# Message weighting ahead of the one-hot in VectorE's order of a step

**Profile.** One profiled execution on the slowest core, in us unless ns is written; L12 is line 12 of the kernel. 1 busy time (PEld: TensorE's weight loads), 2 busy tenths in 40 slices (PEclk: granted clock), 3 DMA queues, 4 the chain that ended last, 5 costly groups with the idle time before them and its releaser, 6 DMA issues. The chain is left out here.

```text
span 1931.2 us, 26037 instructions
## 1 busy us (share of the span) xinstructions
PE 1511.5 (78%) x6004; PEld 1009.4 (52%) x6005; DVE 1526.0 (79%) x2782; ACT 955.1 (49%) x2180; POOL 1081.3 (56%) x1010
## 2 busy tenths in 40 slices
PE   1476977888787888787878787878885198999998
PEld 1365744555455545454545454545554056566676
DVE  6972528898788878888878888878988687998977
ACT  0231045565565656565656555656655254555542
POOL 2723264777676767676767676767740574221300
PEclk9987978999899989999989999989998599999999
DMA  8875034676666666666666666666753532222104
GB/s 227 148 206 186 23 113 146 227 246 225 200 225 221 223 210 228 217 228 222 222 209 229 216 228 217 227 209 228 242 202 106 183 104 84 66 66 66 34 17 136
DMA packets 152558, 338.37 MB, mean 175 GB/s; under 512 B 30292, under 2 KB 110580, under 8 KB 146048
## 3 DMA queue, kind: packets, MB, share of 16 engines
q0 software_dynamic: 42384, 121.60, 22.5%
q10 hardware_dynamic: 14064, 118.23, 16.3%
q1 hardware_dynamic: 96000, 97.42, 16.1%
HBM read 193.52 MB, written 142.83 MB: 174 GB/s over the span
## 5 line engine op out<-in xcount | busy, mean ns | idle before, releaser
L1492 POOL DMA_INDIRECT ring<-table_d,src_sb x800 | 867.9, 1085 | 400.7 <-issue 235.2
L1794 PE MATMUL bank<-ring,rS 128*128 128x264 f32 x1600 | 441.8, 418 | 126.3 <-DVE ring L1591 46.3
L1794 PEld LDWEIGHTS bank<-ring,rS 128*128 128x128 f32 x1600 | 304.0, 200 | 274.5 <-issue 157.0
L1680 ACT ACTIVATE ring<-bank 128x264 f32<-128x264 f32 x800 | 300.0, 392 | 178.8 <-PE bank L1794 155.8
L1591 DVE TENSOR_TENSOR ring<-ring,rS 128x1056 f32<-128x1056 f32 x200 | 251.2, 1256 | 1.4 <-ACT rS L1673 1.4
L2271 PE MATMUL bank<-ring,sde 128*128 128x256 f32 x800 | 183.7, 388 | 10.3 <-ACT sde L2210 10.3
L1330 DVE RECIPROCAL r<-r 128x256 f32<-128x256 f32 x104 | 182.0, 1750 | 2.3
L2257 PE MATMUL bank<-sde,ring 128*128 128x512 f32 (+1 forms) x416 | 176.4, 582 | 4.5 <-ACT sde L2210 3.4
L2271 PEld LDWEIGHTS bank<-ring,sde 128*128 128x128 f32 x800 | 154.7, 195 | 38.8 <-ACT sde L2210 12.2
L1280 DVE TENSOR_TENSOR r<-r 128x512 f32<-128x512 f32 x169 | 117.0, 692 | 64.2 <-ACT r L1177 32.2
L1580 DVE TENSOR_TENSOR rS<-iota_f,rank 128x512 f32<-128x512 f32 x200 | 138.0, 690 | 29.3 <-PE bank L1794 16.8
(11 more groups left out here) (390 smaller groups left out, 2331.9 us busy)
## 6 DMA issues: line engine op xcount, KB each, us to landing
sums_d<-ring ACTq DMA_DIRECT2D x50, 2176.0 KB, 8.4
rS<-rel_dst_d SPq DMA_DIRECT2D x50, 512.0 KB, 4.0
ring<-table_d,src_sb POOLq DMA_INDIRECT x800
table_d<-ring SPq DMA_DIRECT2D x13, 544.0 KB, 6.5
xn_d<-r SPq DMA_DIRECT2D x13, 512.0 KB, 5.9
r<-xn_d SPq DMA_DIRECT2D x13, 512.0 KB, 9.7
fx_d<-r ACTq DMA_DIRECT2D x13, 512.0 KB, 7.7
rS<-xn_d SPq DMA_DIRECT2D x12, 512.0 KB, 3.9
```

Of the source, the lines that this page charges most:

```text
L1492: g_.indirect_dma_start(out=rows[:, q, c, :], out_offset=None, in_=L["table_d"], in_offset=bass.IndirectOffsetOnAxis(ap=src_sb[:, t:t + 1] ...
L1680: act(rows[:, q, c, :].rearrange("p (h r) -> p h r", r=ROW)[:, :, 1:ROW], Z[z_of[q * NC + c]].rearrange("p (h r) -> p h r", h=H), ACT.Copy ...
L1794: mm(Z[z_of[n]], S[:, k % 2, e, :], rows[:, q, c, :].rearrange("p (h r) -> p h r", r=ROW)[:, :, 1:ROW], start=True, stop=True)\
```

**Timings so far.**

| | us |
|---|---|
| median of 3 runs | 1936.18 |
| lowest, highest | 1930.65, 1936.22 |
| the profiled execution, its time | 1932.93 |
| the profiled execution, its span | 1931.2 |
| VectorE busy | 1526.0 (79%) |
| TensorE busy | 1511.5 (78%) |
| GpSimd busy | 1081.3 (56%) |
| ScalarE busy | 955.1 (49%) |

**Reference program.**

```
xn = _layernorm(x, axis=-1)
x = x + gnn(xn, edge_index, ...) + mix(xn[None], ...)[0]
x = x + ffn(_layernorm(x, axis=-1)[None], ...)[0]
...
scores = leaky_relu(s_src[src] + s_dst[dst], negative_slope=0.2)
m = segment_max(scores, dst, num_segments=n)
e = exp(scores - m[dst])
denom = segment_sum(e, dst, num_segments=n)
msgs = hh[src] * (e / denom[dst])[:, :, None]
out = segment_sum(msgs, dst, num_segments=n).reshape(n, H * D)
```

**Change tried.** In VectorE's order the two calls of a quarter change places. The waits stand inside the two functions and move with them; the other engines' programs are the same. The first pair, ahead of the loop, stays as it was.

```diff
                         if k < 3 or before_end(i, q, 1):
+                            messages(i, q + (k + 1) // 4, (k + 1) % 4)
                             one_hot_sum(i, 4 * q + k + 1)
-                            messages(i, q + (k + 1) // 4, (k + 1) % 4)
```

**After the run.** Run time stayed within half a per cent, up by 0.49%.

| | kernel before | changed kernel |
|---|---|---|
| median of 20 runs | 1935.43 us | 1943.36 us |
| lowest, highest | 1925.51, 1941.21 us | 1931.17, 1951.36 us |
| the profiled execution, its span | 1931.2 us | 1948.7 us |
| granted clock of TensorE over that span | 0.929 | 0.914 |
| TensorE busy in it | 1511.5 us | 1540.7 us |

The ratio of the times is 1.0049, with a 95% interval of 1.0029 to 1.007: the changed kernel is slower. The profiled execution of the changed kernel is one of its slower ones, so the 17.5 us between the two spans is more than the 7.9 us between the medians. The clock of 0.914 is no exception: in the changed kernel's 20 runs it lies between 0.907 and 0.918, in 46 runs of the kernel before that were taken beside the experiments between 0.923 and 0.935.

The account below looks back on a forecast made before the run. VectorE (84% busy) and TensorE (81%) were taken as close to a shared bound. Of 10 to 13 us of recoverable VectorE waiting about half, 5 us, was counted: 1936 - 5 = 1931 us, range 1917 to 1941.

Parts of the forecast that it names:

- The step that failed: In a quarter's pair on VectorE: where it waits for neither result, the end is the same in either order, 0.69 + 1.26 us.
- The strongest way to the slower side: First quarter of a step: VectorE stands 0.3 us on average in 50 steps, 15 us, about 1951 us; slower had chance 0.15.
- The saving: Ahead of VectorE's one-hot: messages fill the wait for TensorE's buffer, recovering some 10 to 13 us of 29.3 us.
- Half of the saving: VectorE's wait for ScalarE's root, 34.1 us in nine waits, swallows gains shortly ahead; about half of 10 to 13 us counts.
- The weight copy on ScalarE: On ScalarE: released 0.6 us earlier, but the evictions behind it wait for TensorE's sums anyway.

**Why the prediction was wrong.**

The measured time, 1943.36 us, lies above the range of 1917 to 1941 us, and on the other side of the 1935.43 us of the kernel before.

**The main cause.** The new order shortens the way through the third step, and TensorE then runs more of its work at half clock, mainly at two other places, which costs more than was saved. From the third step's first pair (one-hot and messages of a quarter) to the fourth step's second pair a turn takes 28.97 us instead of 30.14 in the mean of eight turns. But in the following 8.7 us, where the kernel before ran at full clock in all ten turns looked at, the changed kernel has 3.4 us at half clock in every one and takes 9.71 us; and around the first step's third quarter it is at half clock for part of the way in all of nine turns, the kernel before in four of nine, which makes 18.45 us of 16.60. Together a turn is 2.07 us longer in the two profiled executions, whose spans differ by 17.5 us (the medians by 7.9): 1.17 us were saved, 2.46 us went where there is more half clock, and 0.78 us are a longer pause of ScalarE early in the turn (5.96 us in place of 5.19), for which TensorE waits; why it grew is not shown. From 300 to 1500 us TensorE was at half clock for 200 us against 142.

**That it is the clock more than the order.** In the kernel before itself, of nine turns the five without half clock around the first step's third quarter take 95.3 to 95.4 us, the four with it 99.2 to 99.9 us. With the new order in the third step alone, the two places that slow down have the old order, and the kernel took 1952.93 us, against 1935.53 for the kernel before, measured beside it. In it the stretch in the fourth step took 8.68 us at full clock and 9.95 us in the one turn in which the clock fell there, and ScalarE's pause was nearly as in the kernel before (5.32 us against 5.19). With useless matmuls in TensorE's pauses, which cut the half clock to 58 us (old order) and 50 us (new order), the new order was the faster: 1943.04 against 1953.6 us, and 1933.17 against 1939.19 us with fewer of them. With the fewer ones ScalarE's pause is the same in both orders (6.05 and 6.04 us), so it has no part in their difference. That the new order would be faster than the kernel before if the clock cost nothing is not shown: the fillers cost time themselves.

**The step that failed.** The prediction said that where VectorE waits for neither result the pair ends at the same moment in either order, so that the change could only take waiting away. That holds for VectorE. It took TensorE's speed as given: no term of the sum stood for the clock, although the profile of the kernel before shows slices at 0.8 in the middle of the loop. In its place the runs showed 2.46 us a turn of loss with 7.2 us more half clock, against 1.17 us saved; a shift of about a microsecond was enough to change where the clock falls. Nor had the sum a term for ScalarE's pause, 0.78 us a turn.

**The strongest way to the slower side** was said to be the messages coming before the copied weights, 15 us. It did not happen: of VectorE's 5.5 us of idle time ahead of the messages 1.4 is for that copy, as before.

**The saving** came out near the size named, by luck, and from other waits. The prediction gave 10 to 13 us recovered ahead of the one-hot, from the buffer that TensorE frees; VectorE's idle time ahead of the pair fell by 12.8 us (30.7 to 17.9). But only 4.4 us of that is waiting for TensorE (16.8 to 12.4); the other 12.5 us ahead of the one-hot, mostly pauses of about 0.23 us behind an operation of VectorE itself (7.9 us of them behind the copy of the last maximum), went to nothing, and 4.1 us came up ahead of the messages (1.4 to 5.5). Half of the saving was to be swallowed by VectorE's wait for a root from ScalarE; from 500 to 1300 us that wait grew by 1.5 us alone (34.1 to 35.6), while two others, behind TensorE's slower work, grew by 15.5 and 9.5 us.

**The weight copy on ScalarE**, said to be released 0.6 us earlier without use, was of use: behind it ScalarE squares for the mixing branch, and VectorE's wait for that fell from 1.38 to 0.78 us in the third step.

**How it falls.** In the fourth step TensorE waits 1.19 us before the second quarter's sums in the kernel before and goes on at full clock; in the changed kernel it waits 0.89 us, and the eight records of the sums take 3.31 us in place of 2.04. So it isn't the length of that one pause: with the new order in the third step alone, the pause is 1.18 to 1.19 us in all ten turns looked at, and the clock falls in one of them. The Trainium skill, "TensorE: Matmul & The Clock Gate", section "A second HAM failure mode: psum-queue depth-cycling", tells of short idle times between groups of matmuls that make the clock swing between its two levels and cost throughput. This trace agrees in that the longest pause of TensorE shortly before the fall at this place is 0.88 to 0.95 us in the ten turns of the changed kernel; which pause makes the clock fall no run shows. What differs between the cases is also how far the sums lie behind the start of the last drop: 25.2 us in one turn of the kernel before (drop at 827.6 us, sums at 852.81) and 23.3 us in one turn of the changed kernel (834.6 and 857.91); with the new order in the third step alone, 24.4 to 24.6 us in the nine turns without a fall and 23.4 us in the one with it. Whether that distance decides is left open; no run changed it by itself.

**What to carry to other kernels.**

Where TensorE is busy four fifths of the time with pauses of some microseconds, look at the granted clock of each stretch of a turn before and after a change, and give the clock a term in the sum, with room for either sign: here 1.2 us saved in a turn came back as 2.5 us where the clock was lower and 0.8 us in a pause of another engine. To price it, compare the same stretch at both clocks in one kernel: the same 8.7 us of work took 1.3 us more with 3.4 us of it at half clock. And half clock isn't always a loss: where TensorE waits anyway, as in the third step here, the stretch was 30.1 us long at 0.89, at 0.94 and at 1.00; with those waits filled by other matmuls 6.8 us at half clock cost 2.1 us in it.

**What the runs showed of the hardware.**

A small change moves the clock: an exchange of two operations that neither adds nor removes work took the half clock between 300 and 1500 us from 142 to 200 us, and the exchange in one step of four to 191 us, with a larger loss (17.4 us) than the whole change (7.9 us).

Fillers that keep TensorE busy in its pauses raise the clock (half clock 58 and 50 us of 1200) but are not free: a matmul of 128 by 256 in f32 took 0.45 us, two records, and the kernel before became 18 us slower with 25 of them in a turn and 5 us slower with 15. Placed at one pause alone, they drove the drop to others.

A turn of the loop has a pause on ScalarE, 5.1 to 5.5 us in the kernel before and 5.25 to 6.6 us in the changed one, for which the list of waits names no releaser. In each of these pauses two packets of instructions, 16 KB together, are moved, and it ends 1.4 to 1.6 us after the second has landed, so it looks like a wait for the program. TensorE waits behind it early in the turn, and with it the kernel; no run changed it by itself.
